# The dense attention's opening in another order, with batch 0's keys stacked from ScalarE's queue

### What is the reference?

```python
def proj(x, W, b):
    return (x @ W.T + b).reshape(B, N, H, dk).transpose(0, 2, 1, 3)
qh = proj(q, Wq, bq)          # q: layer-normed x; k, v: ctx
kh = proj(k, Wk, bk)
vh = proj(v, Wv, bv)
score = jnp.einsum('bhnd,bhmd->bhnm', qh, kh)
score = jnp.where(mask, jnp.float32(-1000000000.0), score)
attn = jax.nn.softmax(score, axis=-1)
x = jnp.einsum('bhnm,bhmd->bhnd', attn, vh)
x = x.transpose(0, 2, 1, 3).reshape(B, N, D)
return x @ Wo.T + bo
```

### What was edited?

In layer 0, batch 0's key stack is issued by ScalarE; SyncE stores the query parts without it in between and sends the first unseen keys next. ScalarE copies the kept rows between the splits of batch 1 and makes the later floors before it waits for the unseen keys. The other mask items follow the heads from the eighth on. The statistics of tiles 4 to 7 come after batch 0's maxima; those of the last eight tiles, their root, and the split of the output bias move into the loop's first batch, and the bias is waited for at the first output projection and not ahead of the loop. In both layers ScalarE issues batch 0's maximum rows, and both halves of batch 1's stack are issued ahead of the loop.

```diff
--- before.py
+++ after.py
@@ -285,7 +285,7 @@
             fall = mp[32:33, 0, :]
             names += " counts every keep keepdiag floor item_ps item unseen_out bo_step bo_out"
             bo_part = c.bo_part
-        names += " k_first"
+        names += " k_first m_first"
         first_tiles = (0, QT, 2 * QT, 4 * QT, NT)
         s = sems(nc, f"a{layer}", names)
 
@@ -424,10 +424,14 @@
                 return_rows()
                 mark_rows()
             store_part(0, 1)
-            stack_first(1, slice(0, H), "k_first")
             if sparse:
+                stack_first(1, slice(0, H), "k_first")
                 fetch(2)
-            store_part(0, 0)
+                store_part(0, 0)
+            else:
+                store_part(0, 0)
+                sp.wait_ge(s["item"], 4)
+                sp.dma_start(c.unseen_dram[0:2].rearrange("(o b) k -> o (b k)", o=1), c.unseen[:, 0:2 * S]).then_inc(s["unseen_out"], 16)
             stack_first(0, slice(0, H // 2), "stack_lo")
             stack_first(0, slice(H // 2, H), "stack_hi")
             if sparse:
@@ -437,25 +441,23 @@
             sp.wait_ge(s["k_first"], SLOTS * 16)
             store_parts(1)
             stack(1, 1, 0)
+            stack(1, 1, 1)
             if not sparse:
-                sp.wait_ge(s["item"], 4)
-                sp.dma_start(c.unseen_dram[0:2].rearrange("(o b) k -> o (b k)", o=1), c.unseen[:, 0:2 * S]).then_inc(s["unseen_out"], 16)
-            max_rows(0, 0)
-            if not sparse:
-                sp.wait_ge(s["bo_step"], 5)
-                sp.dma_start(c.bo3[:, :], bo_part).then_inc(s["bo_out"], 16)
                 sp.wait_ge(s["item"], 16)
                 sp.dma_start(c.unseen_dram[2:B].rearrange("(o b) k -> o (b k)", o=1), c.unseen[:, 2 * S:]).then_inc(s["unseen_out"], 16)
             for i, p, has_max, has_prep in steps(sp):
                 if has_prep:
                     load(i + 2, p)
-                if has_max:
+                if has_max and later(i):
                     stack(i + 1, 1 - p, 1)
                 if has_prep:
                     store_parts(i + 2)
                     stack(i + 2, p, 0)
                 if has_max:
                     max_rows(i + 1, 1 - p)
+                if not sparse and not later(i):
+                    sp.wait_ge(s["bo_step"], 5)
+                    sp.dma_start(c.bo3[:, :], bo_part).then_inc(s["bo_out"], 16)
 
 
 
@@ -656,6 +658,20 @@
                     act.wait_ge(s["p"], H * (b - 1))
                 nc.scalar.copy(counts[p][:, :], c.allowed[:, bass.ds(b, 1), :].rearrange("p o q -> p (o q)")).then_inc(s["counts"], 1)
 
+            def stack_first_keys():
+
+                act.wait_ge(s["k_sent"], 16)
+                for slot, part in enumerate(K_PART):
+                    act.dma_start(ks[0][slot * DK:(slot + 1) * DK, :, :],
+                                  c.parts_dram[1, part].rearrange("(h d) q -> d h q", d=DK)).then_inc(s["k_first"], 16)
+
+            def first_max_rows():
+
+                for a, split in enumerate(("m_step", "m_parts")):
+                    row = SROWS + a * NC
+                    act.wait_ge(s[split], 1)
+                    act.dma_start(qs[0][row:row + NC, :, :], mp[0:NC * H, a, :]).then_inc(s["m_first"], 16)
+
             def fall_in(b, p):
 
                 act.dma_start(ks[p][FALL:KROWS, :, :], c.unseen_dram[bass.ds(b, 1), :].unsqueeze(1).broadcast_to([1, H, S])
@@ -673,26 +689,28 @@
                 middle(0, 0, qf, s["q_rest"], s["q_mid"])
                 woT_in(0)
                 allow(1, 0)
+                stack_first_keys()
                 allow(2, 1)
                 unseen_in(3, 0)
+                act.wait_ge(s["keep"], 2)
                 high(1, 0, qf, s["qf"], s["q_sent"], s["q_hi"])
+                kept_in(4, 1)
                 middle(1, 0, qf, s["q_rest"], s["q_mid"])
+                kept_in(5, 2)
                 k_high(1)
+                kept_in(6, 3)
                 middle(1, 1, kf, s["k_rest"], s["k_mid"])
-                root(2)
+                floor_rows(2 * QT, NT)
                 count_in(0, 0)
                 act.wait_ge(s["unseen_out"], 16)
                 fall_in(0, 0)
                 fall_in(1, 1)
-                act.wait_ge(s["keep"], 2)
                 for g in range(1, 4):
-                    kept_in(3 + g, g)
-                floor_rows(2 * QT, NT)
-                for b in range(2, B):
-                    allow(5 + b, b)
-                for g in range(1, 4):
-                    unseen_in(12 + g, g)
-                root(3)
+                    allow(4 + 3 * g, 2 * g)
+                    allow(5 + 3 * g, 2 * g + 1)
+                    unseen_in(6 + 3 * g, g)
+                first_max_rows()
+                root(2)
             if sparse:
                 high(0, 1, kf, s["kf"], s["k_sent"], s["k_hi"])
                 middle(0, 1, kf, s["k_rest"], s["k_mid"])
@@ -723,14 +742,17 @@
                         count_in(i + 1, 1 - p)
                     if n == TURN_C and has_prep:
                         c_out(i + 2, p)
+                    if n == 12 and not sparse and not later(i):
+                        root(3)
                     if n == 4:
                         if sparse:
                             act.wait_ge(s["added"], 2)
                             act.wait_ge(s["pairs"], B - 2)
                         else:
                             act.wait_ge(s["unseen_out"], 32)
+                            act.wait_ge(s["item"], 16)
+                        if not sparse and later(i):
                             act.wait_ge(s["bo_out"], 16)
-                            act.wait_ge(s["item"], 16)
                         load_weights(i)
                     if n == QUERIES + 1 and has_prep:
                         q_high(i + 2)
@@ -803,7 +825,9 @@
             def max_parts(b):
                 dve.wait_ge(s["mT_ps"], b + 1)
                 if later(b):
-                    dve.wait_ge(s["m_rows"], 32 * b)
+                    dve.wait_ge(s["m_first"], 32)
+                if later(b, 2):
+                    dve.wait_ge(s["m_rows"], 32 * (b - 1))
                 n = NC * H
                 nc.vector.tensor_scalar(mp[0:n, 0, :], M1[0:n, 0:S], -1.0, None, ALU.mult).then_inc(s["m_step"], 1)
                 dve.wait_ge(s["m_step"], b + 1)
@@ -857,6 +881,20 @@
                     nc.vector.bn_aggr(c.mv[:, t, :], c.stat[:, t, :]).then_inc(s["var"], 1)
                 dve.wait_ge(s["var"], hi - base)
                 nc.vector.tensor_scalar(c.mv[:, lo:hi, 1], c.mv[:, lo:hi, 1], LN_EPS, None, ALU.add).then_inc(s["eps"], 1)
+
+            def split_bias():
+
+                dve.wait_ge(F["bo"], 16)
+                bo, left = c.bo_row, c.bo_rest
+                nc.vector.tensor_copy(bo_part[:, 0, :], bo).then_inc(s["bo_step"], 1)
+                dve.wait_ge(s["bo_step"], 1)
+                nc.vector.tensor_tensor(left, bo, bo_part[:, 0, :], ALU.subtract).then_inc(s["bo_step"], 1)
+                dve.wait_ge(s["bo_step"], 2)
+                nc.vector.tensor_copy(bo_part[:, 1, :], left).then_inc(s["bo_step"], 1)
+                dve.wait_ge(s["bo_step"], 3)
+                nc.vector.tensor_tensor(left, left, bo_part[:, 1, :], ALU.subtract).then_inc(s["bo_step"], 1)
+                dve.wait_ge(s["bo_step"], 4)
+                nc.vector.tensor_copy(bo_part[:, 2, :], left).then_inc(s["bo_step"], 1)
 
             def deviations(n):
                 g = slice(first_tiles[n], first_tiles[n + 1])
@@ -911,29 +949,20 @@
                 q_rest(1)
                 q_low(1)
                 k_rest(1)
-                k_low(1)
-                dve.wait_ge(F["x_rest"], 16)
-                take(2)
-                deviations(2)
             if sparse:
                 dve.wait_ge(s["mzero"], 1)
             for n in range(H):
                 maximum(0, n)
+                if n == 1 and not sparse:
+                    k_low(1)
             max_parts(0)
-            take(3)
-            deviations(3)
-            if not sparse:
-                dve.wait_ge(F["bo"], 16)
-                bo, left = c.bo_row, c.bo_rest
-                nc.vector.tensor_copy(bo_part[:, 0, :], bo).then_inc(s["bo_step"], 1)
-                dve.wait_ge(s["bo_step"], 1)
-                nc.vector.tensor_tensor(left, bo, bo_part[:, 0, :], ALU.subtract).then_inc(s["bo_step"], 1)
-                dve.wait_ge(s["bo_step"], 2)
-                nc.vector.tensor_copy(bo_part[:, 1, :], left).then_inc(s["bo_step"], 1)
-                dve.wait_ge(s["bo_step"], 3)
-                nc.vector.tensor_tensor(left, left, bo_part[:, 1, :], ALU.subtract).then_inc(s["bo_step"], 1)
-                dve.wait_ge(s["bo_step"], 4)
-                nc.vector.tensor_copy(bo_part[:, 2, :], left).then_inc(s["bo_step"], 1)
+            if sparse:
+                take(3)
+                deviations(3)
+            else:
+                dve.wait_ge(F["x_rest"], 16)
+                take(2)
+                deviations(2)
```

(26 more changed lines are left out.)

### What did one profiled run look like?

How to read it: one execution, slowest core, us unless ns; L and a number is a source line. 1 busy time by engine, 2 the same in 40 slices (tenths; PEclk the granted TensorE clock), 3 DMA queues, 4 the chain that set the end, 5 groups by cost and what they waited for, 6 DMA issues and landing times. The chain is left out here.

```text
span 1021.0 us, 19967 instructions
## 1 busy us (share of the span) xinstructions
PE 831.7 (81%) x6406; PEld 628.1 (62%) x6407; DVE 645.3 (63%) x1350; ACT 457.2 (45%) x763; POOL 424.6 (42%) x412
## 2 busy tenths in 40 slices
PE   5448999999984869999955899999885639999954
PEld 4326656566542859999832566666553639999941
DVE  5456688887733632222258799999976756656657
ACT  4254434444341344444241666666562225555522
POOL 2104676656783022222121355556453015555522
PEclk9678999999997579999975999999997559999987
DMA  6604445445412201111066555554311202222235
GB/s 170 136 23 124 106 105 143 110 126 116 120 43 69 97 27 42 32 41 32 22 119 170 134 137 131 139 142 137 100 45 53 83 22 68 70 70 72 70 113 169
DMA packets 127715, 95.10 MB, mean 93 GB/s; under 512 B 15994, under 2 KB 120607, under 8 KB 127520
## 3 DMA queue, kind: packets, MB, share of 16 engines
q1 hardware_dynamic: 104976, 58.75, 23.3%
q10 hardware_dynamic: 17104, 20.25, 6.0%
q0 software_dynamic: 5568, 15.25, 5.0%
HBM read 66.88 MB, written 26.50 MB: 91 GB/s over the span
## 5 line engine op out<-in xcount | busy, mean ns | idle before, releaser
L719 ACT ACTIVATE a_pt<-ps 128x512 f32<-128x512 f32 x256 | 144.9, 598 | 162.5 <-PE ps L1059 146.0
L477 POOL TENSOR_TENSOR a_pt<-a_pt,a_counts 128x512 int32<-128x512 int32 x128 | 163.8, 1303 | 120.7 <-ACT a_pt L719 120.0
L801 DVE TENSOR_REDUCE a_m<-ps 128x2 f32<-128x512 f32 (+1 forms) x256 | 164.6, 680 | 53.7 <-PE ps L1039 35.7
L1036 PE MATMUL ps<-a_ks,a_qs 96*128 96x256 bf16 x512 | 115.1, 294 | 46.2 <-DVE a_m L801 21.8
L1839 PE MATMUL ps<-f_xsT,f_w 128*128 128x128 f32 x1232 | 150.8, 279 | 0.0
L1839 PEld LDWEIGHTS ps<-f_xsT,f_w 128*128 128x128 f32 x1232 | 146.2, 196 | 0.1
L1869 PE MATMUL ps<-w,f_hT 128*128 x616 | 142.8, 380 | 2.1 <-DVE f_y L1676 1.3
L1869 PEld LDWEIGHTS ps<-w,f_hT 128*128 128x128 f32 x616 | 112.6, 190 | 15.8 <-issue 2.9
L1649 DVE TENSOR_TENSOR f_hT<-ps,f_b 128x512 f32<-128x512 f32 (+1 forms) x58 | 50.2, 866 | 111.0 <-PE ps L1839 109.9
L830 DVE RECIPROCAL a_sums<-a_sums 128x128 f32<-128x128 f32 x128 | 112.8, 919 | 6.4 <-ACT a_out L606 6.4
L1059 PE MATMUL ps<-a_qs,a_ks 99*128 99x256 bf16 (+1 forms) x512 | 94.9, 277 | 18.3 <-ACT a_pt L719 11.0
(11 more groups left out here) (286 smaller groups left out, 1264.4 us busy)
## 6 DMA issues: line engine op xcount, KB each, us to landing
w<-in_L_ffn_W ACTq DMA_DIRECT2D x32, 512.0 KB, 4.1
parts<-a_parts SPq DMA_DIRECT2D x32, 384.0 KB, 3.0
a_qs<-parts SPq DMA_DIRECT2D x192, 64.0 KB, 2.8
a_ks<-parts SPq DMA_DIRECT2D x168, 64.0 KB, 2.9
normed<-f_xn SPq DMA_DIRECT2D x8, 512.0 KB, 3.3
w<-results SPq DMA_DIRECT2D x10, 256.0 KB, 6.5
ctx<-in_ctx SPq DMA_DIRECT2D x8, 256.0 KB, 3.3
ctx_carried<-in_ctx SPq DMA_DIRECT2D x8, 256.0 KB, 4.2
```

The costliest lines, as they stand in the source:

```text
L477: nc.gpsimd.tensor_tensor(bits, bits, counts[p][:, :], ALU.mult).then_inc(s["p"], 1)
L719: nc.scalar.activation(pt[:, n % PB, :], ps_st[:, n % 2, :], ACT.Exp).then_inc(s["p" if sparse else "exp"], 1)
L801: nc.vector.tensor_reduce(dst, src, AX.X, ALU.max).then_inc(s["max"], 1)
L1036: op = nc.tensor.matmul(ps_s[:, n % 2, t * S:(t + 1) * S], qs[p][0:SROWS, head(n), t * P:(t + 1) * P], ks[p][0:SROWS, head(n), :], start=T ...
```

### How fast was the old version?

| | |
|---|---|
| time, median of three | 1027.26 us |
| the profiled execution's own time | 1022.73 us |
| its span in the profile | 1021.0 us |
| TensorE busy | 831.7 us (81%) |
| VectorE busy | 645.3 us (63%) |
| ScalarE busy | 457.2 us (45%) |
| GpSimd busy | 424.6 us (42%) |

### Faster or slower?

Run time went down by 0.78%.

The changed kernel takes 1017.28 us (median of 5 runs, 1016.55 to 1018.73) against 1025.36 us for the kernel before in the same session: 8.1 us less, ratio 0.9922, 95% interval 0.9900 to 0.9945. Measured again beside an experiment it took 1016.28 us against 1023.18, ratio 0.9929 (0.9913 to 0.9945). The prediction was 1013 us with a range of 1005 to 1020: the direction and the range hold, and the saving of 14 us was too large by 6. (It was taken off 1027.26 us, the median of three runs of the kernel before; with two runs more that median is 1025.36.)

What follows compares the result with a forecast made beforehand. Three waits of TensorE were taken to bound the opening: gains of 4.5, 6.5 and 6.3 us sum to 17.3, less 3 given back, net 14 us, so 1013 us from 1027.26, range 1005 to 1020.

Steps and rivals of the forecast that it cites:

- The stall in the maxima: Layer 0's opening: TensorE's wait for ScalarE, held by the late small transfer of unseen keys, goes; 6.5 us won.
- The queries sooner by 4.5 us: Layer 0's opening: with key transfers on ScalarE's queue, query transfers are issued at 32 us instead of 36.55.
- The wait for the bias and its price: Entry into layer 0's loop: bias and last statistics leave the path, 6.3 us won; batch 0 gives back 3 us.
- The sum to the loop: Layer 0's opening: the three gains sum to 17.3 us; first key-major scores start near 63 instead of 80.18 us.
- The later phases should carry it unchanged: After layer 0's opening: the net 14 us stays unchanged to the end, 1013 us from 1027.26.
- The way to the other side: Opening: ScalarE's rows hold TensorE at low clock, moved statistics stall batch 0; about 1030 us; chance of slower 0.02.

### Why was the prediction right in direction and too large?

The main cause of the measured saving is the order of the mask work in layer 0: unseen keys sent early, kept rows and floors made before ScalarE waits for them, the other mask items behind heads 7 to 15. Alone on the kernel before it took 1017.13 us against 1024.55, 7.4 us less, and the whole change saves 8.1. The other parts nearly cancel: key transfers from ScalarE's queue give 2 to 3 us and the deferral about 1, and the new order of batch 1's stack in layer 1 takes back 3 to 4. The parts in layer 0 add up to 10.5 to 11.5 us, and with layer 1 put back as it was the kernel took 1013.19 us, 11.4 less than the 1024.55 before. Not tested alone are the maximum rows on ScalarE's queue and the early stack of batch 1 in layer 0, and the three steps within the mask order.

- **The stall in the maxima (said: 6.5 us).** Right in mechanism. TensorE's wait of 6.57 us for ScalarE's copy of the kept rows vanished, and the maxima of batch 0 were done 7.9 us sooner with this part alone. All parts together shortened the time from the first score to the last maximum by 11.8 us; of the other 3.9 us, some 2.8 came off as the statistics of tiles 4 to 7 no longer interrupted the maxima (TensorE's wait of 2.83 us for them with the mask order alone), which the prediction had not counted.
- **The queries sooner by 4.5 us.** This step failed in its size. The issue did move, from 36.55 to 31.75 us, but the first scores moved by 1.6 us only. I took landing times from a stretch where the DMA engines had a pause; with keys, queries and unseen keys side by side a query transfer landed in 5.6 us and not in 2.8. With the keys back on SyncE's queue the scores came at 41.65 us against 40.09, and the kernel took 1019.28 us against 1017.28.
- **The wait for the bias and its price (said: 6.3 us won, 3 given back).** The way from the maxima to the first exponential did get 5.9 us shorter (7.7 us against 13.5). The size of what comes back failed. Undone in the changed kernel, this part made the first xT copy of the loop (a copy that ScalarE makes early in each batch) 9.3 us later, but the kernel only 1.1 us slower (1017.38 against 1016.28). Batch 0 took 37.0 us with the deferred work inside and 31.8 without, 5.2 us more. TensorE's waits for VectorE's maxima, between which the deferred statistics stand, grew from 3.7 to 7.5 us, and its waits for ScalarE's exponentials, with two table loads of 1.28 us around one square root, from 0.5 to 3.5. In its section "What ACT_TABLE_LOAD costs" the page "ScalarE: Activation LUTs" of the Trainium skill puts a switch of tables at about 2.66 us, a load of 1283 ns and a drain of 1380. The load is what the trace shows. The drain isn't seen: from the end of one exponential (87.10 us) to the start of the next (89.93) both switches and the root took 2.8 us, and the measurement decides.
- **The sum to the loop (said: 17.3 us).** 19.2 us measured, by terms that erred in both directions: 1.6 us for the queries, 11.8 in the maxima, 5.9 from there to the exponentials. That the sum came near is partly luck. Layer 0 ended 13.2 us sooner in the profiles, close to the 14 I gave for the whole.
- **"The later phases should carry it unchanged."** This is the step that failed most, with 3 to 4 of the 6 us by which the saving was too large. The diff changes layer 1 too: the second half of batch 1's stack is issued ahead of the context load, so twelve transfers stand before it, and TensorE waits 3.38 us for the context. With layer 1 put back the kernel took 1013.19 us, with the stack's place alone put back 1013.35, against 1017.28 and 1016.28. The other 2 to 3 us are the lead that melts otherwise: with layer 1 put back the saving was 11.4 us and not 14. That its time equals the forecast of 1013 is chance, as the forecast started 2.7 us higher, from 1027.26. I read the opening of layer 0 line by line and did not ask what the shared lines do in layer 1.
- **The way to the other side**, ScalarE as the spine that holds TensorE at a low clock, did not happen: after its floors ScalarE stood idle for 5 us before the next mask item, and the granted clock in 40 to 50 us rose from 0.50 to 0.81.

### What carries over to other kernels?

When a helper serves two layers, trace the diff once through each: a reorder that fills a gap in one put a 3.4 us wait for the context load into the other and cost 3 to 4 us. Moving an issue to another queue helps only as far as the DMA engines have room; read their busy share in that stretch before counting the issue's lead as gain. And look for the cheap wait at the head of a busy engine's list: one small transfer, issued late, held twelve floors and the mask items behind it, and putting this order right was worth 7.4 us.

### What was not expected of the hardware?

The same 64 KB transfer landed in 2.8 us or in 5.6 us, by what else was in flight. A lead of 9.3 us at the entry into a pipelined loop came down to 4.1 us one batch later and to 1.1 us in the time, though the work was only moved. And maximum rows sent from ScalarE's queue while SyncE's queue was full kept TensorE 4.13 us, against 1.52 us when they stood in SyncE's own queue ahead of the stack, though the two kernels' medians are 0.2 us apart. The same layer with its transfers in the same order ran one stretch of 10 us at a granted clock of 0.66 in one profile and of 1.00 in another.
